# The first layer's experts on rows sorted by expert, in pairs of tiles

### What does this kernel compute?

```python
# NUM_EXPERTS, TOP_K = 8, 2; HID = 352; dim = 256
scores = jax.nn.sigmoid((xf @ gate_w.T).astype(jnp.float32))
_, sel = jax.lax.top_k(scores + expert_bias, TOP_K)
top_scores = jnp.take_along_axis(scores, sel, axis=-1)
flat_sel = sel.reshape(-1)
counts = jnp.bincount(flat_sel, length=NUM_EXPERTS)
order = jnp.argsort(flat_sel, stable=True)
routed_in = xf[order // TOP_K] * top_scores.reshape(-1)[order][:, None]
seg = jnp.repeat(jnp.arange(NUM_EXPERTS), counts)        # owner of each sorted row
onehot = jax.nn.one_hot(seg, NUM_EXPERTS)
h = _masked_grouped_mm(routed_in.astype(bf16), w_up.astype(bf16), onehot)
h = jnp.square(jax.nn.relu(h.astype(bf16)))
routed_out = _masked_grouped_mm(h.astype(bf16), w_down.astype(bf16), onehot).astype(bf16)
hs = jnp.square(jax.nn.relu(xf @ shared_w_up.T))
shared_out = hs @ shared_w_down.T                        # f32
combined = jnp.zeros((flat_sel.shape[0], dim)).at[order].set(routed_out)
out = combined.reshape(-1, TOP_K, dim).sum(axis=1) + shared_out
```

### What was edited?

The first layer's routed experts go over to rows sorted by expert. Each half (a sequence of 1024 tokens) gets 24 tiles of 128 slots, worked in 12 pairs of tiles; a tile belongs to one expert. Two scaled bf16 copies of each token's row are scattered to their slots in DRAM, pairs of tiles are loaded from there (up to four pairs ahead), and results are stored in DRAM and gathered per token. TensorE reads a pair's two owners into registers and addresses the weights with them in place. Weights are cast to bf16 by a DRAM-to-DRAM transfer during the first attention. The middle of the program is now a list of steps too, on all eight PSUM banks; the first half's projection is woven into the last unit of the first attention. The second layer's buffers of sorted rows are cleared during the second attention and no longer in the middle. The middle bf16 piece of queries and keys is made by ScalarE and no longer by VectorE. Not shown below: shared network, norms, latent projections and routing become steps with the same arithmetic as before.

```diff
+TOP0 = 2
+SLOTS0 = (S * TOP0 // P + E0) * P
+NQ0 = SLOTS0 // (2 * P)
+NROW = 8 * TOP0
+UPW, WCAT = KD * HID, KD * HID + 3 * D
...
+def shared_steps(c):
+    return [("sup", c, m) for m in range(len(HCH))] + [("sdn", c, half) for half in range(2)]
+def pair_steps(b, q):
+    out = [("pt", b, q + 2)] if q + 2 < NQ0 else []
+    if 0 <= q + 1 < NQ0:
+        out += [("pu", b, q + 1, 0), ("pu", b, q + 1, 1)]
+    return out + ([("pd", b, q)] if q >= 0 else [])
+def latent_steps(c):
+    out = [("ytr", c, k) for k in range(KD)] + [("lat", c, 0), ("lat", c, 1)]
+    for i in range(4):
+        out += [("pc", 4 * c + i), ("pm", 4 * c + i)]
+    return out + [("vv", c, 0), ("vv", c, 1)]
+def norm_steps(b):
+    return [("ystat", b, c, half) for c in range(2) for half in range(2)] + [("ysd", b)] + \
+        [("ynorm", b, c, half) for c in range(2) for half in range(2)]
+def middle():
+    p1 = project_steps(1)
+    at = [p1.index(x) for x in (("xpr", 1, 0, 0), ("xstat", 1, 0, 0), ("xstat", 1, 1, 0), ("xnorm", 1, 0, 0))]
+    r0, r1 = route_steps(0), route_steps(1)
+    out = [("left",)] + p1[:at[0]] + r0[:4] + p1[at[0]:at[1]] + r0[4:5] + p1[at[1]:at[2]] + r0[5:]
+    out += [("xrow", 0)] + p1[at[2]:at[3]] + shared_steps(0) + p1[at[3]:]
+    for q in range(-2, NQ0):
+        out += pair_steps(0, q)
+        if -1 <= q < 2:
+            out += r1[:4] if q < 0 else r1[4:6] if q < 1 else r1[6:] + [("xrow", 1)]
+    out += shared_steps(1)
+    for q in range(-2, NQ0):
+        out += pair_steps(1, q)
+        if q >= 3 and q - 3 < 8:
+            out.append(("comb", 0, q - 3))
+    out += norm_steps(0) + shared_steps(2) + shared_steps(3) + latent_steps(0)
+    tail = latent_steps(1)
+    for t in range(8):
+        out += [("comb", 1, t)] + tail[2 * t:2 * t + 2]
+    return out + norm_steps(1) + latent_steps(2) + latent_steps(3)
...
-        up_sb = arena[:, 0:2816].bitcast(BF16).rearrange("p (k e f) -> p k e f", k=KD, e=E0)
-        dn_sb = arena[:, 2816:5888].bitcast(BF16).rearrange("p (m e d) -> p m e d", m=3, e=E0)
+        wcat = arena[:, 0:E0 * WCAT // 2].bitcast(BF16).rearrange("p (e n) -> p e n", e=E0)
...
+        xrow = arena[:, 8896:10944].bitcast(BF16).rearrange("p (j d) -> p j d", j=NROW)
+        xgT0 = arena[:, 10944:11456].bitcast(BF16).rearrange("p (a i k t) -> p a i k t", a=2, i=2, k=KD)
+        hr0 = arena[:, 11456:12224].bitcast(BF16).rearrange("p (a m t) -> p a m t", a=2, m=3)
+        hq0 = arena[:, 12224:12992].bitcast(BF16).rearrange("p (a m t) -> p a m t", a=2, m=3)
+        xg0 = oN_flat[:, 0:1024].bitcast(BF16).rearrange("p (a i d) -> p a i d", a=NXG, i=2)
+        yg0 = oN_flat[:, 1024:2048].bitcast(BF16).rearrange("p (a k d) -> p a k d", a=4, k=TOP0)
+        y0 = oN_flat[:, 2048:2816].bitcast(BF16).rearrange("p (a i d) -> p a i d", a=NY, i=2)
...
-            sp.wait_ge(late, 1)
-            for g, n in enumerate(SLOTS):
-                for i in range(4):
-                    r = n // 4
-                    sp.dma_start(xs_d[g][i * r:(i + 1) * r, :].rearrange("(p r) (a d) -> p (r a) d", p=P, d=P),
-                                 zero.unsqueeze(1).broadcast_to([P, 2 * r // P, P])).then_inc(xs_clear, 16)
+            for i in range(4):
+                if i == 0:
+                    sp.wait_ge(w0_cast, 16)
+                sp.dma_start(wcat[:, 2 * i:2 * i + 2, :].rearrange("p e n -> p (e n)"),
+                             w0_d[:, 2 * WCAT * i:2 * WCAT * (i + 1)]).then_inc(w_moeb, 16)
+            def load_pair0(b, q):
+                qq = NQ0 * b + q
+                if qq >= NXG:
+                    b_, q_ = divmod(qq - NXG, NQ0)
+                    sp.wait_ge(mx_mm[0], STEPS[0].where[("pt", b_, q_)][0] + 1)
+                sp.dma_start(xg0[:, qq % NXG, :, :],
+                             xs0_d[b][2 * P * q:2 * P * (q + 1), :].rearrange("(i p) d -> p i d", p=P))\
+                  .then_inc(xg0_in[qq % NXG], 16)
+            def store_pair0(b, q):
+                qq = NQ0 * b + q
+                sp.wait_ge(y0_in, qq + 1)
+                sp.dma_start(ys0_d[b][2 * P * q:2 * P * (q + 1), :].rearrange("(i p) d -> p i d", p=P),
+                             y0[:, qq % NY, :, :]).then_inc(y0_out[qq % NY], 16)
+            bank, n = STEPS[0].bank_uses(("xot", 1, 1, KD - 1))
+            sp.wait_ge(mx_free[0][bank], n)
+            for b in range(B):
+                sp.wait_ge(sc0_out[b], 16 * NROW)
+                for q in range(NXG):
+                    load_pair0(b, q)
+                for q in range(NQ0):
+                    if q + NXG < NQ0:
+                        load_pair0(b, q + NXG)
+                    store_pair0(b, q)
...
+            nc.gpsimd.dma_start(w0_d, w_cat).then_inc(w0_cast, 16)
...
+            def scatter0(b):
+                pool.wait_ge(pos_in[0], b + 1)
+                for t in range(8):
+                    for k in range(TOP0):
+                        pool.wait_ge(xrow_in[k], 8 * b + t + 1)
+                        nc.gpsimd.indirect_dma_start(
+                            xs0_d[b], bass.IndirectOffsetOnAxis(posu[:, 8 * b + t, k:k + 1].bitcast(U32), 0),
+                            xrow[:, TOP0 * t + k, :], None).then_inc(sc0_out[b], 16)
+            def gather0(t):
+                b = t // 8
+                if t % 8 == 0:
+                    for a in range(NY):
+                        pool.wait_ge(y0_out[a], 16 * len(range(a, NQ0 * (b + 1), NY)))
+                if t >= 4:
+                    pool.wait_ge(comb0, t - 3)
+                for k in range(TOP0):
+                    nc.gpsimd.indirect_dma_start(
+                        yg0[:, t % 4, k, :], None, ys0_d[b],
+                        bass.IndirectOffsetOnAxis(posu[:, t, k:k + 1].bitcast(U32), 0))\
+                      .then_inc(yg0_in[t % 4], 16)
+            def batch_bias(b):
+                pool.wait_ge(x_norm[1], 4 * b + 4)
+                for c in (2 * b, 2 * b + 1):
+                    hc = h[:, c * TQ:(c + 1) * TQ, :]
+                    nc.gpsimd.tensor_tensor(hc, hc, bp_sb[:].unsqueeze(1).broadcast_to([P, TQ, D]), ALU.add)\
+                      .then_inc(biased, 1)
...
+            scatter0(0)
+            scatter0(1)
+            bank, n = STEPS[0].bank_uses(("xot", 1, 1, KD - 1))
+            pool.wait_ge(mx_free[0][bank], n)
+            for t in range(12):
+                gather0(t)
             pool.wait_ge(w_l1, 16 * 11)
-            add_bias(8, bp_sb)
-            for s in range(NPC0, NPC0 + 16):
-                third_part(s, QW)
+            for q in range(4):
+                third_part(NPC0 + q, QW)
+            gather0(12)
+            gather0(13)
+            third_part(NPC0 + 4, QW)
+            gather0(14)
+            third_part(NPC0 + 5, QW)
+            gather0(15)
+            third_part(NPC0 + 6, QW)
+            third_part(NPC0 + 7, QW)
+            batch_bias(0)
+            for q in range(8, 16):
+                third_part(NPC0 + q, QW)
+                if q == 11:
+                    batch_bias(1)
...
+                def pair_square(b, q, part):
+                    qq = NQ0 * b + q
+                    dve.wait_ge(hr_in, 2 * qq + part + 1)
+                    if part == 0:
+                        x = hr0[:, qq % 2, 0:2, :]
+                        nc.vector.tensor_tensor(hq0[:, qq % 2, 0:2, :], x, x, ALU.mult).then_inc(hq_in, 1)
+                    else:
+                        x = hr0[0:96, qq % 2, 2, :]
+                        nc.vector.tensor_tensor(hq0[0:96, qq % 2, 2, :], x, x, ALU.mult).then_inc(hq_in, 1)
+                def rows_by_gate(b):
+                    if b:
+                        dve.wait_ge(sc0_out[b - 1], 16 * NROW)
+                    for t in range(8):
+                        nc.vector.tensor_scalar(xrow[:, TOP0 * t, :], xn[:, 8 * b + t, :], gk0[:, 8 * b + t, 0:1], None,
+                                                ALU.mult).then_inc(xrow_in[0], 1)
+                def combine0(b, i):
+                    t = 8 * b + i
+                    bank, n = steps.bank_uses(("sdn", t // 4, (t // 2) % 2))
+                    dve.wait_ge(free[bank], n)
+                    dve.wait_ge(yg0_in[t % 4], 16 * TOP0 * (t // 4 + 1))
+                    link(nc.vector.tensor_tensor(h[:, t, :], yg0[:, t % 4, 0, :], h[:, t, :], ALU.add))
+                    nc.vector.tensor_tensor(h[:, t, :], yg0[:, t % 4, 1, :], h[:, t, :], ALU.add).then_inc(comb0, 1)
...
+                def pair_columns(b, q, k, bank):
+                    act.wait_ge(mx_mm[0], k + 1)
+                    nc.scalar.activation(xgT0[:, q % 2, :, :, :].rearrange("p i k t -> p (i k t)"),
+                                         ps[:, bank, 0:256].bitcast(BF16), ACT.Copy).then_inc(free[bank], 1)
+                def pair_relu(b, q, part, k, bank):
+                    qq = NQ0 * b + q
+                    act.wait_ge(mx_mm[0], k + 1)
+                    if part == 0:
```

(166 more changed lines are left out.)

661 lines of the change are left out of this document (264 added, 397 removed).

### What does the profiler show before the change?

How to read it: one execution, slowest core, us unless ns; L and a number is a source line. 1 busy time by engine, 2 the same in 40 slices (tenths; PEclk the granted TensorE clock), 3 DMA queues, 4 the chain that set the end, 5 groups by cost and what they waited for, 6 DMA issues and landing times. The chain is left out here.

```text
span 1088.1 us, 16758 instructions
## 1 busy us (share of the span) xinstructions
PE 908.5 (83%) x5542; PEld 531.9 (49%) x5542; DVE 669.7 (62%) x1706; ACT 525.6 (48%) x793; POOL 301.3 (28%) x376
## 2 busy tenths in 40 slices
PE   4757899999999898887779999999987569998800
PEld 2424433333576565563333444444443558997700
DVE  2495577775356667665379888888834553345623
ACT  1222156677526455455222666666664236665500
POOL 7673300000100100004221222122212776045165
PEclk9889779999979999999766999999988879999955
DMA  4014325240599200002934233344000979889653
GB/s 139 22 58 80 89 45 70 40 76 11 111 293 287 62 1 1 1 0 80 152 118 59 41 45 47 46 60 59 2 1 20 392 245 314 243 279 289 204 157 104
DMA packets 111726, 118.08 MB, mean 109 GB/s; under 512 B 12049, under 2 KB 96193, under 8 KB 110625
## 3 DMA queue, kind: packets, MB, share of 16 engines
q1 hardware_dynamic: 104048, 95.20, 35.6%
q0 software_dynamic: 7600, 21.90, 6.9%
HBM read 65.40 MB, written 54.42 MB: 110 GB/s over the span
## 5 line engine op out<-in xcount | busy, mean ns | idle before, releaser
L1169 ACT ACTIVATE arena<-ps 128x1024 f32<-128x1024 f32 (+5 forms) x288 | 240.6, 881 | 173.3 <-PE ps L1446 171.9
L1485 PE MATMUL ps<-ks,arena 96*128 96x307 bf16 (+4 forms) x640 | 188.2, 343 | 7.0 <-issue 1.8
L1446 PE MATMUL ps<-arena,ks 97*128 97x512 bf16 (+5 forms) x576 | 153.7, 352 | 0.3
L761 DVE TENSOR_REDUCE mA<-ps 128x1 f32<-128x512 f32 (+3 forms) x216 | 135.0, 665 | 22.2 <-PE ps L1490 13.5
L1463 PE MATMUL ps<-arena 128*32 128x512 f32 (+5 forms) x1152 | 136.0, 544 | 2.4 <-ACT arena L1169 1.2
L1485 PEld LDWEIGHTS ps<-ks,arena 96*128 96x128 bf16 x640 | 57.8, 99 | 136.7 <-issue 44.4
L761 DVE TENSOR_REDUCE mbf<-ps 128x1 bf16<-128x307 f32 x256 | 103.7, 472 | 20.4 <-PE ps L1485 19.6
L1099 DVE COPY tail<-wbig 128x512 f32 x128 | 56.4, 440 | 81.7 <-issue 49.9
L692 POOL DMA_INDIRECT oN<-sorted_y,wk_sb x64 | 62.9, 982 | 95.5 <-DMA sorted_y<-tail 66.7
L1401 PE MATMUL ps<-tail 128*128 128x128 f32 x512 | 69.7, 279 | 8.4 <-ACT tail L1337 5.3
L1446 PEld LDWEIGHTS ps<-arena,ks 97*128 97x128 bf16 (+2 forms) x576 | 58.3, 111 | 34.2 <-ACT arena L1169 10.9
(11 more groups left out here) (195 smaller groups left out, 1455.4 us busy)
## 6 DMA issues: line engine op xcount, KB each, us to landing
sorted_x<-wk_sb SPq DMA_DIRECT2D x8, 2048.0 KB, 17.5
ks<-sorted_x SPq DMA_DIRECT2D x64, 256.0 KB, 3.9
sorted_y<-tail SPq DMA_DIRECT2D x64, 256.0 KB, 3.2
arena<-q_parts SPq DMA_DIRECT2D x96, 128.0 KB, 4.5
wbig<-in_e_w SPq DMA_DIRECT2D x8, 1024.0 KB, 16.4
q_parts<-arena SPq DMA_DIRECT2D x16, 384.0 KB, 2.5
ks<-k_parts SPq DMA_DIRECT2D x48, 128.0 KB, 7.5
k_parts<-arena SPq DMA_DIRECT2D x8, 384.0 KB, 2.5
```

Of the source, the lines that this page charges most:

```text
L761: nc.vector.tensor_reduce(o, ps[:, bank, 0:per * w].rearrange("p (j k) -> p j k", j=per), AX.X, ALU.max).then_inc(free[bank], 1)
L1169: nc.scalar.activation(pT[0:n, g % 2, 2 * pair:2 * pair + 2, 0:w], ps[0:n, 2 * pair:2 * pair + 2, 0:w], ACT.Exp).then_inc(p_in[layer], 1)
L1446: mm = pe.matmul(ps[0:n, 2 * pair + j, 0:w], ks[0:QROWS + 1, a, hd, c * chunk:c * chunk + n], qs[0:QROWS + 1, a, hd, qh * QW + q0:qh * QW ...
L1485: mm = pe.matmul(ps[:, bank, j * w:(j + 1) * w], qs[0:QROWS, a, hd + j, qt * P:(qt + 1) * P], ks[0:QROWS, a, hd + j, k0:k0 + w], start=(j ...
```

### How fast was the old version?

| | before |
|---|---|
| time, median of 3 runs | 1087.96 us (1085.34 to 1093.47) |
| profiled execution, its time | 1089.85 us |
| profiled execution, its span | 1088.1 us |
| TensorE matmul busy | 908.5 us (83%), 5542 instructions |
| TensorE weight load busy | 531.9 us (49%) |
| VectorE busy | 669.7 us (62%) |
| ScalarE busy | 525.6 us (48%) |
| GpSimd busy | 301.3 us (28%) |
| granted TensorE clock, mean | 0.905 |

### What was predicted before the run?

The prediction took TensorE to set the pace where the change acts. Sparse pairs -35, scatters, gathers and last normalization +15, projection -8 and latent stage -12 made -40 us: 1048 us, range 1015 to 1072 us.

### Did it help?

Slower: a run takes 1.3% more time than it did.

The change made the kernel slower. The median is 1104.05 us (1100.24 to 1111.33), against 1088.15 us for the kernel before on the same chip: a ratio of 1.0126, with a 95% interval of 1.0077 to 1.0175. The profiled executions have spans of 1098.5 and 1088.1 us.

What follows compares the result with a forecast made beforehand.

Steps and rivals of the forecast that it cites:

- a pair at 3.1 us, and 75 us for all 24: First layer's routed experts: 2.0 us of TensorE work, 0.8 us of register reads, plus hand-offs; 35 us less than 110.
- The shared network "stays": First layer's experts: of 153 us, what is not routed was taken as the shared network, unchanged by the change.
- 110 us of routed work to save from: First layer's experts before the change: about 110 of the 153 us counted as dense routed work, to become 75 us.
- Scatters and gathers: Around the first layer's pairs: 16 scatters for each half at 1.0 us and as many gathers, mostly covered; 10 us charged.
- The last gathers: After the second half's pairs: gathers lie beside shared work, with 5 us charged for the last normalization.
- The latent stage: Latent projections behind the first layer's experts: with 16 us of idle TensorE, to give back about 12 us.
- Projection: Projection ahead of the experts: weaving half into attention mostly moves TensorE's work and saves about 8 us.

### Why was the prediction wrong?

The prediction was 1048 us, faster by 40; the kernel got slower by 1.3% (a span of 1098.5 us for 1088.1).

**The step that failed most: a pair at 3.1 us, and 75 us for all 24.** It was put together from 22 matmuls at the array's rate (2.0 us), two register reads (0.8 us) and hand-offs. The pairs took 50.8 + 48.1 = 98.9 us, 24 us more, or 4.1 us a pair. What was left out is that an address that depends on an owner is computed in TensorE's own instruction stream, once for every matmul: 18 times 46 ns a pair, which with the rest of the stream puts 128-column matmuls 0.13 us apart instead of 0.055 us. This is the main cause of the measured outcome. With owners that are constants, and nothing else changed (the result is another one, the work the same), the kernel took 1079.43 us, 1.1% under the kernel before instead of 1.3% over it, and the pairs took 66.7 us. With the reads kept and the addresses constant the pairs took 70.3 us, so taking away the computations alone gives 28.6 of the 32.2 us. The forecast had counted the reads, at 0.8 us a pair (0.94 us by their records); what they cost beside computed addresses was not measured. The dense loop computed addresses too, 144 of them at 46 ns for its up-matmuls, but those had 512 columns, and six of them took 1.47 us with computed and 1.46 us with constant addresses. With 128 columns the computation shows.

The Trainium skill ("TensorE: Matmul & The Clock Gate", section "Wait — 56ns, not 53.3ns?") gives 55.6 ns from start to start for back-to-back matmuls of 128 columns at 2.4 GHz. The run with constant owners agrees: 12 of them in 0.83 us, the last of them 0.22 us long, are (0.83 - 0.22) / 11 = 55 ns apart. The 0.13 us with computed addresses is measured here.

**The clock is not the cause.** The granted clock is 0.60 and 0.63 in the two stretches of pairs, a mix of its two levels of 1.2 and 2.4 GHz, and was 0.98 in the dense stage. But one pair at the full level and one at the half level each took 3.93 us. The clock came back to 0.87 and 0.98 when the addresses were constants, so it is a consequence. What it costs afterwards is small: the 12 shared matmuls right behind each stretch of pairs took 6.35 and 6.44 us instead of 5.31 us.

**The shared network "stays", and 110 us of routed work to save from: both mis-sized.** I split the 153 us from 333 us on into 110 us routed and 43 us shared. But the first of the shared network's four quarters ran before 333 us. The whole shared network took 43.9 us, and the dense routed work 121.3 us. So going from dense to sparse saved 121.3 - 98.9 = 22.4 us where I had 35: of the 24 us that the pairs took too long, the larger amount of dense work gave 11 back, which is luck. The shared network now takes 18.1 + 13.1 + 25.5 = 56.7 us, 12.8 more. TensorE waits 8.7 us in it for VectorE's squares; the kernel before shows no such wait. There a down-product began with the first piece of 128 hidden rows as soon as it was squared, behind eight transposes of the experts, and now it begins only when all three pieces are squared. That this order is the reason is read from the code and was not tested. In the first quarter, besides, the 24 down-matmuls took 8.56 us, instead of 5.46 us in the others, with a granted clock of 0.81 in that stretch. That was ahead of any pair.

**Scatters and gathers: half right.** The first half's scatters were charged 10 us beyond cover, but TensorE waited 1.6 us for rows. The last gathers were to lie beside shared work with 5 us left over, and TensorE waited 20.3 us for the second half's normalized rows. The latent stage was to give back 12 us and took 14.8 us more. Moving those gathers and additions ahead of the latent steps removed the 20.3 us, but 16.7 us of them came back as other waits, and the kernel took 1097.7 us (ratio 1.0020). The price of this order lies between the 2.3 us that the profiled executions show and the 1.1 to 1.2% of the timed runs; which is nearer stays open. This stage missed its forecast by 22 us, almost as much as the pairs missed theirs, and what the rest of it comes from stays open. With this change and constant owners together the kernel took 1066.74 us (ratio 0.9767), so the two costs add up, and the forecast of 1048 us is still not reached.

**Projection: wrong.** Weaving half of it into the attention was to save 8 us. From the first scores to the shared network's start, attention, projection and gates take 185.2 us, after 182.5. No run takes the weaving back, so what it gave by itself stays open. **Not foreseen:** the first scores start 4.2 us later, 2.4 us of it because a small transfer waits beside the new cast of the weights. Clearing the second layer's rows inside the second attention cost nothing that shows (528.8 us for the rest, after 530.5).

Against the forecast, pairs (+24), dense work to save from (-11), shared network (+13), latent stage with its norm (-7 forecast, +14.8 measured: +22), projection (-8 forecast, +2.7 measured: +11), start (+4), scatters (-10) and the rest (-2) make +51 us, which within rounding is the distance from -40 to +10.4 us.

### What carries over to other kernels?

When work is made sparse with owners known only at run time, count the instruction stream of the engine that uses the owner as well as its array: here each matmul carried an address computation of its own, and those of 128 columns ran 0.13 us apart instead of 0.055. With a register that served all pairs of a half the addresses were computed only once, 24 instead of 288 times for the up-matmuls, and the cost was gone. So what this case suggests is fewer computed addresses or longer matmuls behind each. A window cut by time can hold work of its neighbour's stage: before splitting it into terms, look up in the timeline where each part runs. Removing one long wait shows its worth only when the engines that feed the same consumer have slack behind it: look at what would hold that consumer next before crediting the gain.

### What did the runs show of the hardware that was not expected?

- A matmul of 128 columns whose weight address is computed just before it starts 0.13 us after the one before, at either clock level. With the address ready it is 0.055 us at the full level. The computation's own record is 46 ns.
- A register read on TensorE shows 0.30 + 0.15 + 0.02 us. 48 of them, 22.5 us by their records, made pairs with constant addresses longer by 3.6 us in one trace each, all of it in the first half's pairs (30.6 and 30.7 us in the second half's), and the timed ratios do not differ. There TensorE also waited for ScalarE and VectorE without the reads.
- The granted clock fell to 0.60 with TensorE 82% busy by its records (41.76 of 50.80 us), and was 0.98 with 75% busy (22.84 of 30.60 us) in the second half's pairs with constant owners. Records at the low clock are longer, so the busy share of a profile does not tell the clock.
- Beside a 3 MB cast from DRAM to DRAM the loads of keys of 38 KB landed after 10.3 us (median of 12), where another stretch of the same run has 4.4 us, and TensorE waited 11.9 us. The Trainium skill ("DMA: Bandwidth & Descriptors", section "Issuing engines are not separate DMA queues") says that transfers of all issuing engines run on the same 16 DMA engines and interleave; the trace agrees.
